# Ordering the second tile table, loading y early, and moving combine and weight-copy work between engines

### Which function is being tuned?

```python
xhat = _ln_stats(x)
router_logits = (xhat * router_ln_w + router_ln_b) @ router_w + router_b
routing_weights, selected = jax.lax.top_k(router_logits, K)          # K = 2
routing_weights = jax.nn.softmax(routing_weights, axis=-1)
xn = xhat[None] * exp_ln_w[:, None, None, :] + exp_ln_b[:, None, None, :]
h = jnp.einsum('ebsh,ehi->ebsi', xn, w1) + b1[:, None, None, :]
h = jax.nn.gelu(h, approximate=False)
eo = jnp.einsum('ebsi,eih->ebsh', h, w2) + b2[:, None, None, :]
eo = jnp.moveaxis(eo, 0, 2)
gathered = jnp.take_along_axis(eo, selected[..., None], axis=2)
combined = jnp.sum(routing_weights[..., None] * gathered, axis=2)
return _ln_stats(combined) * out_ln_w + out_ln_b
...
x = x + gb * _L0_ffn_ref(h, ...)
```

### What does the change do?

The second part of the table has 16 bins instead of 8: first, expert by expert, the full tiles that the first twelve batches still need, then, expert by expert, what is left. By tile 55 (`DONE`) every row of these batches is stored. SyncE issues the y loads of groups 0 to 5 (`FULL`) after those stores, and the loads of groups 6 and 7 after all of them; six groups load into the space of `xrow` and `padrow`, which is no longer read by then, the other two into `work`. SyncE's queue still issues all 71 gathers ahead of the y loads. In the combine, the inverse root becomes Ln and Exp on ScalarE, with the table of these functions loaded after the last Gelu, one group ahead of the normalizing (`scales`); the final addition of the first six parts (`POOLED`) moves from VectorE to GpSimd. The copy of the chosen w1 (128x512 per tile) moves from VectorE to ScalarE (`weights`), two tiles ahead.

```diff
+DONE = EARLY * 2 * 4 + NE - 1
+FULL = EARLY
...
+        POOLED = NG - 2
...
-        yk = work[:, 0:NT * 2 * D].rearrange("p (t k d) -> p t k d", k=2, d=D)
+        YW = GROUP * 2 * D
+        homes = [(xrow[:].rearrange("p t w -> p (t w)"), 4), (padrow[:].rearrange("p t w -> p (t w)"), 2), (work, 2)]
+        yk = [home[:, n * YW:(n + 1) * YW].rearrange("p (t k d) -> p t k d", k=2, d=D) for home, count in homes for n in range(count)]
...
-            for r in range(RING["scat"]):
-                sp.wait_ge(S[f"scat{r}"], 16 * len(range(r, NS, RING["scat"])))
...
             for g in range(NG):
+                if g in (0, FULL):
+                    stored = DONE if g == 0 else NS
+                    for r in range(RING["scat"]):
+                        sp.wait_ge(S[f"scat{r}"], 16 * len(range(r, stored, RING["scat"])))
                 load = next(n for n, groups in enumerate(LOADS) if g in groups)
-                sp.dma_start(yk[:, g * GROUP:(g + 1) * GROUP].rearrange("p t k d -> p (t k d)"), yv[:, g, :]).then_inc(S[f"yk_ld{load}"], 16)
+                sp.dma_start(yk[g].rearrange("p t k d -> p (t k d)"), yv[:, g, :]).then_inc(S[f"yk_ld{load}"], 16)
...
-            for g in range(NG):
-                pool.wait_ge(S["ve4_rdy"], g + 1)
-                if g >= 2:
-                    pool.wait_ge(S["yn_rdy"], (g - 1) * GROUP)
-                nc.gpsimd.tensor_tensor(rs4[:, g % 2, :], ve4[:], halves4[:], ALU.pow).then_inc(S["rs4_rdy"], 1)
+            for n in range(POOLED):
+                g, t, w = PARTS[n]
+                pool.wait_ge(S["yo_rdy"], n + 1)
+                xs = x_sb[:, g * GROUP + t:g * GROUP + t + w, :]
+                nc.gpsimd.tensor_tensor(xs, xs, yn[:, g % 2, t:t + w], ALU.add).then_inc(S["out_pool"], 1)
...
-            def hidden(n):
+            chosen = {}
+
+            def weights(n):
...
+                    act.wait_ge(S["ld_w1"], 16)
...
-                e = act.value_load(exp_i[0:1, n:n + 1], min_val=0, max_val=NE - 1)
+                chosen[n] = act.value_load(exp_i[0:1, n:n + 1], min_val=0, max_val=NE - 1)
+                need_tile(act, "up_mm", n - 3)
+                nc.scalar.copy(w1c[:, n % 3], w1s[:, bass.ds(chosen[n], 1), :].squeeze(1)).then_inc(S["w1c_rdy"], 1)
+
+            def hidden(n):
+
+                if not 0 <= n < NS:
+                    return
+                if n == 0:
+                    weights(0)
+                    weights(1)
+                e = chosen[n]
...
                 last.then_inc(S["hid_rdy"], 1)
+                weights(n + 2)
...
+            nc.scalar.preload_act_table_set("natural_log_exp_and_others")
+
+            def scales(g):
+
+                if g >= NG:
+                    return
+                act.wait_ge(S["mv4_rdy"], g + 1)
+                nc.scalar.activation(ln4[:, g % 2, :], mv4[:, g % 2, :, 1], ACT.Ln, bias=eps4[:]).then_inc(S["rs4ln_rdy"], 1)
+                act.wait_ge(S["rs4ln_rdy"], g + 1)
+                nc.scalar.activation(rs4[:, g % 2, :], ln4[:, g % 2, :], ACT.Exp, scale=-0.5).then_inc(S["rs4_rdy"], 1)
+
+            scales(0)
             for g in range(NG):
+                scales(g + 1)
                 act.wait_ge(S["nmr_rdy"], g + 1)
                 if g >= 2:
-                    act.wait_ge(S["out_rdy"], g - 1)
+                    if g - 2 < POOLED:
+                        act.wait_ge(S["out_pool"], g - 1)
+                    else:
+                        act.wait_ge(S["out_rdy"], g - 1 - POOLED)
...
+            def late_bins():
+
+                link(nc.vector.tensor_tensor(ntile[:], ending[:], first[:, 0:2 * NE], ALU.subtract))
+                link(nc.vector.tensor_tensor_scan(tend[:], ones[0:1, 0:2 * NE], ntile[:], 0.0, ALU.mult, ALU.add))
+                link(nc.vector.scalar_tensor_tensor(out=jump[:], in0=first[:, 1:2 * NE + 1], scalar=float(REGION // P), in1=ending[:], op0=ALU.add, op1=ALU.subtract))
+                link(nc.vector.tensor_scalar(jump[:, NE - 1:NE], jump[:, NE - 1:NE], -float(PADROW // P), None, ALU.add))
...
-                nc.vector.tensor_copy(w1c[:, n % 3], w1s[:, bass.ds(e, 1), :].squeeze(1)).then_inc(S["w1c_rdy"], 1)
                 if n == 14:
                     late_counts()
                 if n == 15:
-                    tile_experts(NA, NS - NA)
+                    late_bins()
                 if n == 16:
-                    tile_rows(NA, NS - NA)
+                    tile_bins(NS - NA, 2 * NE)
                 if n == 17:
+                    late_experts()
+                if n == 18:
+                    tile_rows(NS - NA, 2 * NE)
+                if n == 19:
                     late_rows()
...
-                if g >= 1:
-                    dve.wait_ge(S["rs4_rdy"], g)
-                ts(ve4[:], mv4[:, g % 2, :, 1], EPS, None, ALU.add).then_inc(S["ve4_rdy"], 1)
...
-                dve.wait_ge(S["yo_rdy"], n + 1)
-                tt(xg_, xg_, yg, ALU.add).then_inc(S["out_rdy"], 1)
+                if n >= POOLED:
+                    dve.wait_ge(S["yo_rdy"], n + 1)
+                    tt(xg_, xg_, yg, ALU.add).then_inc(S["out_rdy"], 1)
...
                 need_tile(pe, "w1c_rdy", n)
+                need_tile(pe, "xgT_rdy", n)
...
-                        last = mm(acc_bank[g % 4][:, t % GROUP * D:(t % GROUP + 1) * D], diag[:, t, k, :], yk[:, t, k, :], start=k == 0, stop=k == 1)
+                        last = mm(acc_bank[g % 4][:, t % GROUP * D:(t % GROUP + 1) * D], diag[:, t, k, :], yk[g][:, t % GROUP, k, :], start=k == 0, stop=k == 1)
```

More of the change, by code:

```diff
@@ L113, in build @@
         slot, slot_f = sb("slot", [P, NC2], U32), sb("slot_f", [P, CMAX])
-        count_i, ntile, tend, jump = sb("count_i", [1, NE], I32), sb("ntile", [1, NE]), sb("tend", [1, NE]), sb("jump", [1, NE])
-        taken, ebase = sb("taken", [1, NE + 1]), sb("ebase", [1, NE])
+        count_i, ntile, tend, jump = sb("count_i", [1, NE], I32), sb("ntile", [1, 2 * NE]), sb("tend", [1, 2 * NE]), sb("jump", [1, 2 * NE])
+        ebase, early_i = sb("ebase", [1, NE]), sb("early_i", [1, NE], I32)
+        first, ending = sb("first", [1, 2 * NE + 1]), sb("ending", [1, 2 * NE])
         exp_f, row_f, iota_j = sb("exp_f", [1, NA]), sb("row_f", [1, NA]), sb("iota_j", [1, NA])
@@ L126, in build @@
         bt_sb = sb("bt_sb", [P, NE, BTW])
-        past = sb("past", [1, NE, NA])
+        past = wmod[0:1, 0:2 * NE * NA]
         GROUP = 4
         NG = NT // GROUP
-        halves4, euler = sb("halves4", [P, GROUP]), sb("euler", [P, NT])
+        ln4, euler = sb("ln4", [P, 2, GROUP]), sb("euler", [P, NT])
         ctx = ExitStack()
@@ L176, in build @@
         outf_dram = nc.dram_tensor("outf_dram", [NB, 2, D], F32, kind="Internal").ap()
-        st4, mv4, ve4, rs4 = sb("st4", [P, GROUP, 6]), sb("mv4", [P, 2, GROUP, 2]), sb("ve4", [P, GROUP]), sb("rs4", [P, 2, GROUP])
+        st4, mv4, eps4, rs4 = sb("st4", [P, GROUP, 6]), sb("mv4", [P, 2, GROUP, 2]), sb("eps4", [P, 1]), sb("rs4", [P, 2, GROUP])
         nmr = sb("nmr", [P, 2, GROUP])
@@ L188, in build @@
             scat0 scat1 scat2 scat3 scat4 scat5 scat6 scat7
-            yk_ld0 yk_ld1 yk_ld2 yk_ld3 diag_rdy acc_mm st4_rdy mv4_rdy ve4_rdy rs4_rdy nmr_rdy yn_rdy yo_rdy out_rdy out_st""".split()
+            yk_ld0 yk_ld1 yk_ld2 yk_ld3 diag_rdy acc_mm st4_rdy mv4_rdy rs4ln_rdy rs4_rdy nmr_rdy yn_rdy yo_rdy out_pool out_rdy out_st""".split()
         S = {n: sem(n) for n in names}
@@ L329, in _ @@
             for g in range(NG):
+                if g in (0, FULL):
+                    stored = DONE if g == 0 else NS
+                    for r in range(RING["scat"]):
+                        sp.wait_ge(S[f"scat{r}"], 16 * len(range(r, stored, RING["scat"])))
                 load = next(n for n, groups in enumerate(LOADS) if g in groups)
-                sp.dma_start(yk[:, g * GROUP:(g + 1) * GROUP].rearrange("p t k d -> p (t k d)"), yv[:, g, :]).then_inc(S[f"yk_ld{load}"], 16)
+                sp.dma_start(yk[g].rearrange("p t k d -> p (t k d)"), yv[:, g, :]).then_inc(S[f"yk_ld{load}"], 16)
             for n, (g, t, w) in enumerate(PARTS):
-                sp.wait_ge(S["out_rdy"], n + 1)
+                if n < POOLED:
+                    sp.wait_ge(S["out_pool"], n + 1)
+                else:
+                    sp.wait_ge(S["out_rdy"], n + 1 - POOLED)
                 tiles = slice(g * GROUP + t, g * GROUP + t + w)
@@ L388, in _ @@
             pool.wait_ge(S["set_route"], 2)
-            nc.gpsimd.memset(halves4[:], -0.5)
             nc.gpsimd.memset(euler[:], float(np.e)).then_inc(S["f_halves"], 1)
@@ L830, in _ @@
             link(nc.vector.memset(vec_rows[:], 0.0))
-            nc.vector.memset(taken[:], 0.0)
+            nc.vector.memset(first[:], 0.0)
             nc.vector.memset(low2[:], 0.0).then_inc(S["set_zero"], 1)
@@ L914, in place @@
                 if g == EARLY - 1:
+                    nc.vector.tensor_tensor(early_i[:], counts, ebase[:], ALU.subtract)
```

(45 more changed lines are left out.)

### Where does the old version spend its time?

How to read it: one execution, slowest core, us unless ns; L and a number is a source line. 1 busy time by engine, 2 the same in 40 slices (tenths; PEclk the granted TensorE clock), 3 DMA queues, 4 the chain that set the end, 5 groups by cost and what they waited for, 6 DMA issues and landing times.

```text
span 515.2 us, 11990 instructions
## 1 busy us (share of the span) xinstructions
PE 438.5 (85%) x3266; PEld 362.4 (70%) x3266; DVE 401.9 (78%) x1140; ACT 313.0 (61%) x795; POOL 352.1 (68%) x407
## 2 busy tenths in 40 slices
PE   3689999999889798998997676998999999996760
PEld 1367777777667576776775555997999999996750
DVE  3579999999999999999899754676758877762296
ACT  1166688887678678786786455654555555553153
POOL 3765775689899899899776452674887755664142
PEclk9999999999899999898899585999999999998795
DMA  6940000000000000000000502353433222211823
GB/s 160 249 122 1 6 8 7 1 22 18 24 22 18 18 23 28 12 24 23 16 19 17 186 22 52 77 205 89 109 87 88 76 73 71 66 50 37 326 62 102
DMA packets 33936, 33.69 MB, mean 65 GB/s; under 512 B 7036, under 2 KB 27680, under 8 KB 33744
## 3 DMA queue, kind: packets, MB, share of 16 engines
q1 hardware_dynamic: 27600, 22.39, 15.4%
q0 software_dynamic: 4320, 9.22, 5.4%
q10 hardware_dynamic: 1952, 1.32, 1.0%
HBM read 20.43 MB, written 12.48 MB: 64 GB/s over the span
## 4 chain that ended last, share of the span: by engine, by line
PE 43%; DVE 23%; POOL 16%; issue 8%; ACT 3%; DMA 3%; DVEq 1%; ACTq 0%; POOLq 0%; SPq 0%
PE sa_ps L1580 10%; PE sa_ps L1590 5%; PE bank L1590 5%; POOL xe_dram L376 4%; PE sa_ps L1358 4%; DVE z L1010 3%; POOL lgs L411 2%; PE bank L1497 2%; PE bank L1571 2%; PE bank L1513 2%; DMA y_dram<-work,idxr 2%; POOL rs L559 1%; POOL A_sb L383 1%; PE bank L1555 1%; PE bank L1430 1%
## 5 line engine op out<-in xcount | busy, mean ns | idle before, releaser
L729 ACT ACTIVATE work<-sa_ps,bt_sb 128x128 f32<-128x128 f32 x284 | 81.6, 369 | 65.1 <-PE sa_ps L1580 64.1
L472 POOL DMA_INDIRECT y_dram<-work,idxr x71 | 72.1, 1015 | 45.4 <-DVE idxr L1161 31.8
L376 POOL DMA_INDIRECT xe_dram<-xrow,slot x64 | 72.0, 1125 | 22.8 <-issue 13.9
L1580 PE MATMUL sa_ps<-work 128*128 128x128 f32 x568 | 79.6, 284 | 0.2
L1580 PEld LDWEIGHTS sa_ps<-work 128*128 128x128 f32 x568 | 70.5, 195 | 0.6 <-issue 0.5
L1358 PE MATMUL sa_ps<-Px,wvT 64*128 64x128 f32 (+1 forms) x288 | 41.5, 339 | 3.8 <-DVE Px L1066 3.7
L1358 PEld LDWEIGHTS sa_ps<-Px,wvT 64*128 64x128 f32 x288 | 33.8, 192 | 13.8 <-DVE Px L1066 9.2
L411 POOL TENSOR_TENSOR lgs<-lgs,rsum 128x256 f32<-128x256 f32 x32 | 30.6, 974 | 16.9 <-DVE rsum L1026 16.9
L1590 PE MATMUL sa_ps<-w2s,work 128*128 x288 | 39.1, 279 | 1.7 <-DVE work L1198 1.3
L1590 PE MATMUL bank<-w2s,work 128*128 x280 | 37.3, 276 | 1.5 <-DVE work L1198 1.5
L383 POOL TENSOR_SCALAR_AFFINE_SELECT A_sb<-A_sb 128x768 f32<-128x768 f32 (+1 forms) x32 | 19.9, 646 | 26.4 <-ACT A_sb L695 26.3
(11 more groups left out here) (265 smaller groups left out, 1127.1 us busy)
## 6 DMA issues: line engine op xcount, KB each, us to landing
work<-xe_dram SPq DMA_DIRECT2D x71, 69.5 KB, 1.8
work<-y_dram SPq DMA_DIRECT2D x8, 512.0 KB, 6.4
work<-in_w SPq DMA_DIRECT2D x1, 2048.0 KB, 9.8
outf<-outf_dram SPq DMA_DIRECT2D x1, 2048.0 KB, 9.2
out<-x_sb SPq DMA_DIRECT2D x7, 256.0 KB, 2.3
y_dram<-work,idxr POOLq DMA_INDIRECT x71, 2.3
modb<-mod_dram SPq DMA_DIRECT2D x16, 64.0 KB, 2.8
xe_dram<-xrow,slot POOLq DMA_INDIRECT x64
```

Of the source, the lines that this page charges most:

```text
L376: nc.gpsimd.indirect_dma_start(xe_dram, bass.IndirectOffsetOnAxis(slot[:, 4 * batch + column:4 * batch + column + 1], 0), xrow[:, tile, :] ...
L472: nc.gpsimd.indirect_dma_start(y_dram, bass.IndirectOffsetOnAxis(idxr[:, n % RING["scat"]:n % RING["scat"] + 1], 0), y[:, n % RING["scat"] ...
L729: last = nc.scalar.activation(hid[:, n % 2, c, :], up_bank[n % 2][:, c * P:(c + 1) * P], ACT.Gelu, bias=bt_sb[:, bass.ds(e, 1), B1 - FF + c])
L1580: last = mm(up_bank[n % 2][:, c * P:(c + 1) * P], w1c[:, n % 3, c * P:(c + 1) * P], xgT[:, n % 3, :], start=True, stop=True)
```

### How fast was the old version?

| what | value |
|---|---|
| time, median of 3 runs | 518.48 us (517.6 to 520.86) |
| time of the profiled execution | 516.91 us |
| span of its profile | 515.2 us |
| busy: PE, DVE, ACT, POOL | 85%, 78%, 61%, 68% |
| chain that ended last: PE, DVE, POOL, issue | 43%, 23%, 16%, 8% |
| PE busy at 430 to 470 us | 39.62 of 40 us |
| PE busy at 470 to 480 us | 2.08 of 10 us |
| PE granted clock at 470 to 480 and 480 to 490 us | 0.69 and 0.79 |

### Faster or slower?

Run time went down by 2.7%.

The changed kernel took 505.54 us (median of 10 runs, 503.62 to 507.33); the kernel before took 518.99 us beside it (10 runs, 517.6 to 521.04). That is 13.45 us less; the ratio over the runs side by side is 0.9732, with a 95% interval of 0.9709 to 0.9755 (the two medians alone give 0.9741). The profiled execution took 503.63 us, with a span of 501.9 us, 13.3 us less than before.

The account below looks back on a forecast made before the run. The prediction took TensorE to bound the expert stage and small steps between engines the combine. Gains of 10, 5.4 and about 1 us sum to 16.4, less perhaps one for contention: 503 us, range 498 to 510.

Parts of the forecast that it names:

- The first statistics: Start of the combine: with six groups loaded under the last tiles, first statistics at about 474 us, a gain of 10 us.
- the load of the last two groups: Hand-over to the combine: the late megabyte is needed only some 13 us later, so its load is off the path.
- A turn of the loop: Combine loop: a turn falls from 2.97 to about 2.2 us without the power on GpSimd, saving 5.4 us.
- an estimate of 0.6: Root in the combine: two small ScalarE operations, together 0.6 us, replace the 1.38 us power on GpSimd.
- the 1.95 us: Combine loop: GpSimd's 128x512 addition, taken as twice 974 ns, just fits in a turn.
- one VectorE addition fewer: Combine loop: with the two ScalarE operations, this should bring a turn to about 2.2 us.
- about 1 us more in the last group's own root: End of the combine: the last group's own root saves about 1 us beyond the loop's 5.4 us.
- hold its pace: Expert stage: the w1 copy costs ScalarE 0.5 us a tile against 0.92 us idle, so the pace should hold.
- The slowdown to 520 us: Expert stage: ScalarE's register loads and waits add 0.25 us a tile, 18 us over 71 tiles; slower had chance 0.03.
- 16.4 were worked out: Sum of the gains: 10 us at the first statistics, 5.4 in the loop, about 1 in the last group's root.
- The 1 us set aside for contention at the hand-over: Hand-over from expert stage to combine: contention may take back one us of the gain.

### Why was the prediction right in the time, and where a step missed?

The main cause of the 13.45 us: the y rows of twelve batches are in SBUF when the last tile is done, so the combine no longer waits for the last stores and for a first load. The first statistics of the combine came 9.3 us sooner after the last tile's finish, and 2.0 of these are the first group's 16 matmuls: after 7.3 us without work TensorE's granted clock was 0.50, the lower of its two levels, and they took 3.77 us; without that wait it was 1.00, and they took 1.80. With all y loads put back behind all stores, the kernel took 514.39 us instead of 505.54, and the stretch from the last tile's finish to the end grew from 26.77 to 35.80 us. The rest comes from the faster loop of the combine: with its old loop put back (roots on GpSimd, sums on VectorE) the kernel took 510.64 us and that stretch 32.85. The two add up: 9.0 and 6.1 us are 15.1, and in the kernel before that stretch was 42.22 us, 15.45 longer than in the changed one.

Point by point:

- The first statistics were forecast at about 474 us, 10 us sooner. They start 1.68 us after the start of the last tile's finish instead of 10.98, a gain of 9.3 (at 476.81 us instead of 483.96, as the last tile itself ended 2.15 us later). The step was right in its mechanism and 0.7 us too large, since the first group's matmuls (1.80 us) still run when VectorE is done with the last tile; the load of the last two groups, which waits for all stores, was off the path too, since TensorE never waited for it.
- A turn of the loop was forecast at 2.2 us instead of 2.97. The seven turns took 14.35 us instead of 20.80, 2.05 each, so this saved 6.45 us and not 5.4. A turn is now about VectorE's own work (statistics 0.88, moments 0.38, multiplication 0.69, shift 0.16 us), and no longer the chain through a power of 1.38 us on GpSimd. Ln and Exp took 0.51 us against an estimate of 0.6. GpSimd's sum took 1.27 us; the 1.95 us that the prediction worked out from an attention operation (974 ns for half the size) was too long. The Trainium skill ("GPSIMD Engine Reference", section "4.1 Engine selection") puts elementwise work with two inputs at about twice VectorE's time on GpSimd; this trace agrees, with 1.27 against 0.69 us for the same sum.
- Of the two moves in the loop, the root's is the one that pays. With all sums back on VectorE and the roots left on ScalarE, the kernel took 503.62 us, and the stretch behind the last tile 27.53 us, against 26.77 in the changed kernel and 32.85 with the roots put back too. With the roots alone put back it took 516.0 us, as GpSimd's sum then held up VectorE's small operation behind the root (1.23 us instead of 0.16). The prediction took "one VectorE addition fewer" for a gain in time; the loop did get 2.8 us shorter by it, but the end gave 2.0 of them back.
- The step that failed is "about 1 us more in the last group's own root". The root itself did come sooner: VectorE's shift, the small operation that uses it (mean times root), started 1.97 us after the start of the last statistics instead of 2.99. But from there to the end of the span it was 10.74 us instead of 10.44, 0.3 longer. Two things took the gain. First, ScalarE now computes the last root ahead of normalizing the group before it: that normalizing started 1.77 us after the start of the last statistics instead of 0.12, VectorE waited 1.16 us for it, and its last sum ended 6.30 us after the start of the last statistics instead of 6.07 (with the old loop put back it was 0.12 and 6.07 again, with only the sums put back 1.78 and 6.31). Second, the prediction let the end hang on the last root and the outputs behind it, and in both kernels it hangs on GpSimd: its closing drain ends 7.2 us after its last operation, and the span right behind. Before, that operation was the last power, which ended 2.96 us after the start of the last statistics; now it is the sixth sum, 3.28 us after it. SyncE, which waits for the outputs to land, was through about 2 us before that drain in both. That the end hangs on GpSimd is shown by a memset of 0.12 us added on GpSimd behind VectorE's last sum: it made the stretch from the last tile's finish to the end 3.12 us longer, and nobody reads what it writes. With the sums on VectorE, GpSimd's drain was over 18 us before the end, which came 2.4 us after VectorE's last sum instead of 4.4.
- The expert stage was to hold its pace with the copy of w1 on ScalarE. It did: from the first up matmul to the last tile's finish it took 153.07 us instead of 154.90, and with the copy back on VectorE the kernel took 506.12 us, even with 505.54. The copy took 0.63 us instead of the estimated 0.5, and a cost that the prediction didn't have is at the stage's start, where the first up matmul comes 1.05 us later, because the first copies wait in ScalarE's queue behind attention work. The slowdown to 520 us that it named as the strongest way to the other side did not come.

In sum the forecast was 503 us and the time 505.54. After the last tile's finish 15.45 us were gained where 16.4 were worked out; that these lie so close is in part luck, as the loop's 1.05 us too much and the end's 1.3 too little nearly cancel. The 1 us set aside for contention at the hand-over was not seen: TensorE was busy for 20.00 of the 20 us from 450 to 470 while the early loads ran. Ahead of the last tile's finish the profiled execution was 2.15 us longer; 1.05 of that is the late first up matmul. The rest is a late attention part (ScalarE's last copy of attention scores, `A_sb`, at 311.64 us against 308.71; over the eight profiles of this study 308.71 to 312.03, with the same attention code) less a shorter run of tiles (153.07 us against 154.90; 153.07 to 156.13 in the runs with the copy on ScalarE), and the runs show no cause for either.

### What carries over to other kernels?

When a stage ends in stores that the next stage loads back, order the work so that most of the rows are final early, and load them while the last tiles run: here that was worth 9 of the 15 us gained behind the last tile, and TensorE, busy for 20.00 of 20 us meanwhile, showed no cost. In a loop between engines compare two lengths, the chain through the slow operation and the own work of the busiest engine, and move what sits on the longer one; moving the other (here the sums) may change the time little. Look at what each engine does last before the program closes: here the end was set by GpSimd's last small operation and not by the last output.

### What did the runs show of the hardware?

- GpSimd's closing drain ended 7.2 us after its last operation in all eight traces here, whether that was a power, a sum, a memset or a scatter, and in seven of them the span ended 0.2 to 0.3 us behind it. TensorE's drain took 1.9 to 2.5 us and lay well before the end. What GpSimd does in these 7.2 us the traces don't show.
- With the roots put back on GpSimd and six sums left there, VectorE's shift, which reads two small tiles of SBUF, took 1.23 us instead of 0.16 when GpSimd's 128x512 sum had started just before it (487.46 us, the shift 487.52), and ended with that sum; with the sums moved to VectorE it took 0.16 again. VectorE's statistics, which read PSUM, took 0.88 us beside such a sum and without one. The Trainium skill ("SBUF — State Buffer", section "SBUF: two separate sides") says that VectorE and GpSimd share a pair of ports under an exclusive lock, for VectorE operations with two SBUF inputs (against a GpSimd operation that reads SBUF) among others, and that the one that comes second waits for the whole instruction of the first; this trace agrees, with the 1.23 us. In the changed kernel the sum starts just behind the shift (491.13 us, the shift 491.08 at 0.16) and falls on the statistics, so no such cost is seen there.
